# Relation sums: node tiles ranked on the chip by their visits, rows gathered per visit, and each tile's product placed behind the step by which the tile is sure to be whole

**Profiler page.** How to read it: one execution, slowest core, us unless ns; L and a number is a source line. 1 busy time by engine, 2 the same in 40 slices (tenths; PEclk the granted TensorE clock), 3 DMA queues, 4 the chain that set the end, 5 groups by cost and what they waited for, 6 DMA issues and landing times. The chain is left out here.

```text
span 2003.5 us, 30502 instructions
## 1 busy us (share of the span) xinstructions
PE 1568.2 (78%) x8780; PEld 1269.5 (63%) x8780; DVE 1265.1 (63%) x3688; ACT 699.5 (35%) x1576; POOL 1079.5 (54%) x1102
## 2 busy tenths in 40 slices
PE   1876668787777999999964566675658999977997
PEld 1444346555555777777754466575657999965776
DVE  7887888888888411212267767777785565555335
ACT  2010246667652322222224643333333222122221
POOL 0777777777750677777742077777777545000000
PEclk9887678988988899999977878888898999998999
DMA  5333334444433222332352655445456665301001
GB/s 172 88 89 106 90 110 122 130 126 129 127 86 85 45 68 80 79 103 79 86 180 34 197 158 157 145 147 163 145 169 200 207 207 195 118 1 48 1 4 61
DMA packets 165051, 227.12 MB, mean 113 GB/s; under 512 B 35764, under 2 KB 124118, under 8 KB 162070
## 3 DMA queue, kind: packets, MB, share of 16 engines
q0 software_dynamic: 47392, 105.58, 19.2%
q1 hardware_dynamic: 112864, 114.68, 17.9%
q10 hardware_dynamic: 4630, 4.90, 0.7%
HBM read 172.48 MB, written 105.03 MB: 139 GB/s over the span
## 5 line engine op out<-in xcount | busy, mean ns | idle before, releaser
L474 POOL DMA_INDIRECT edge_rows<-xn_table,edge_source x391 | 376.5, 963 | 263.3 <-issue 117.8
L474 POOL DMA_INDIRECT shared_space<-xn_table,edge_source x391 | 403.0, 1031 | 181.7 <-issue 106.5
L2136 PE MATMUL part<-coef,held 128*128 128x128 f32 x2368 | 347.2, 302 | 155.4 <-ACT held L2122 122.1
L2136 PEld LDWEIGHTS part<-coef,held 128*128 128x128 f32 x2368 | 336.8, 216 | 174.3 <-issue 133.3
L2177 DVE SCALAR_TENSOR_TENSOR window_sums<-window_sums,fine_keep,part 128x256 f32 x592 | 281.5, 475 | 190.7 <-PE part L2136 183.3
L773 PE MATMUL part<-shared_space,hot 128*128 x832 | 278.1, 474 | 98.4 <-DVE shared_space L1163 83.7
L2122 ACT ACTIVATE held<-edge_rows 128x256 f32 x592 | 195.7, 403 | 389.0 <-POOLq L467 224.1
L1501 POOL DMA_INDIRECT gall<-attention_table,attention_source x256 | 246.6, 963 | 86.5 <-issue 61.3
L773 PEld LDWEIGHTS part<-shared_space,hot 128*128 128x128 f32 x832 | 168.9, 228 | 159.8 <-issue 139.4
L1163 DVE TENSOR_TENSOR shared_space<-shared_space,part 128x257 f32 x416 | 174.6, 420 | 68.9 <-DVE shared_space L1163 39.8
L2162 DVE SCALAR_TENSOR_TENSOR coef<-iota,fine_target,slot_coefs 128x128 f32<-128x128 f32 x592 | 203.4, 345 | 6.8 <-PEq L1294 6.8
(11 more groups left out here) (468 smaller groups left out, 1925.4 us busy)
## 6 DMA issues: line engine op xcount, KB each, us to landing
basis_sums<-window_sums SPq DMA_DIRECT2D x74, 1024.0 KB
z<-basis_sums SPq DMA_DIRECT2D x21, 1024.0 KB, 5.3
expert_rows<-ys SPq DMA_DIRECT2D x20, 640.0 KB, 3.5
shared_space<-expert_rows SPq DMA_DIRECT2D x25, 512.0 KB, 6.0
W<-in_L_ffn_W SPq DMA_DIRECT2D x20, 512.0 KB, 4.8
gall<-attention_digits SPq DMA_DIRECT2D x32, 256.0 KB, 3.4
shared_space<-xn_table,edge_source POOLq DMA_INDIRECT x391
edge_rows<-xn_table,edge_source POOLq DMA_INDIRECT x391
```

The costliest lines, as they stand in the source:

```text
L474: pool.indirect_dma_start(rows[:, b % ring, 0:D], None, table, bass.IndirectOffsetOnAxis(ap=esrc[:, b:b + 1].bitcast(U32), axis=0)).then_i ...
L2136: mm = nc.tensor.matmul(part[n][:, c * P:(c + 1) * P], held[n][:, c * P:(c + 1) * P], coef[n][:, :, :].rearrange("p b w -> p (b w)"), star ...
```

**Timings so far.**

- median of 3 runs: 2002.2 us (2000.92 to 2005.3)
- the profiled execution's own time: 2005.26 us
- its span, first to last instruction: 2003.5 us
- TensorE / weight load / VectorE busy: 1568.2 / 1269.5 / 1265.1 us
- GpSimd / ScalarE busy: 1079.5 / 699.5 us
- first layer, its gathers: 47.9 to 586.8 us
- relation sums, from the first gather to the last sum: 1148.7 to 1756.7 us
- left products and transposes: 1758.5 to 1792.7 us
- router, and the wait for its experts' weights: to 1815.3 us
- experts and output: to 2003.5 us

**Computes.**

```python
def _L1_gnn_ref(h, src, dst, rel_type, norm, bases, w_comp):
    weight = jnp.einsum('rb,bio->rio', w_comp, bases)      # 32 relations, 8 bases, 256 x 256
    xw = jnp.einsum('ni,rio->nro', h, weight)
    msg = xw[src, rel_type] * norm
    out = jax.ops.segment_sum(msg, dst, num_segments=h.shape[0])
    return jax.nn.relu(out)
...
x = x + _L1_gnn_ref(_layernorm(x, axis=-1), src, dst, edge_type_32, edge_weight1, L1_gnn_bases, L1_gnn_w_comp)
x = x + _L1_ffn_ref(_layernorm(x, axis=-1)[None], ...)[0]
```

**Modification.**

1. **Visits.** A visit is a pair of a block and a node tile that it touches: 391 blocks give at most 415, and 416 (VISITS) are laid out. VectorE counts each tile's visits, ranks the tiles (fewest visits first, the 53-node tile always last), and lays visits out tile after tile in that order. TensorE selects, by one-hot products, each visit's targets, relations, weights, window bounds and sources. All this stands in the first five of the ten counting steps of the first layer. The selection for the relation slots (`choose(1, ...)`) goes from before the steps into the sixth; the five fine words follow in the sixth to tenth, one whole word a step.
2. **Gathers.** The relation sums gather 416 visits in place of 391 blocks.
3. **Products.** With tiles in rising order of visits, the first t + 1 hold at most (t + 1)/24 of all slots of the 24 full tiles, for any edges. `FLUSHED` becomes 3, 6, 9, 12 ... 66 for t = 0 to 21. Tile t's product stands in steps FLUSHED + 4 and + 5, one of its 16 parts behind each slot, and its update in step FLUSHED + 6. 22 tiles are mixed, 3 are left for `third_update`.
4. **Order of nodes.** Rank t stands for tile `node_tile[t]`, read into a register wherever X is touched in these two functions, and for the output, which is written tile by tile: 24 DMAs of 128 KB and the small one.

```diff
+SLOTS = EB + NT - 2 + (NT - 1) * (WT - 1)
+FLUSHED = [SLOTS * (t + 1) // (NT - 1) // STEP for t in range(NT - 1)]
+PER_PRODUCT = 2
+MIXED = range(0, NT - 3)
+ASKED, USED, TAKEN = 1, 4, 4 + PER_PRODUCT
-FLUSHED = (EB + WT - 1) // STEP
-MIXED = range(0, NT - ZT)
-ASKED, USED, TAKEN = FLUSHED + 1, FLUSHED + 4, FLUSHED + 5
...
             def read_back(t):
-                for i in (FLUSHED + t - 1, FLUSHED + t):
+                for i in (FLUSHED[t] - 1, FLUSHED[t]):
                     sp.wait_ge(flushed[i % 2], 16 * (i // 2 + 1) + 1)
...
-            gather_blocks(nc, pool, common, 1, esrc, table, rows, RING_T, release)
+            gather_blocks(nc, pool, common, past, VISITS, fine.visited, table, rows, RING_T, release)
...
-                t = mixed_at(i, USED)
-                if t is not None:
+                for half in range(PER_PRODUCT):
+                    t = mixed_at(i - half, USED)
+                    if t is None:
+                        continue
+                    q += half * STEP
...
-                    for o in range(q * K // STEP, (q + 1) * K // STEP):
+                    for o in range(q * K // (PER_PRODUCT * STEP), (q + 1) * K // (PER_PRODUCT * STEP)):
...
             def counting(h):
-                if h in (2, 4, 6):
-                    (window_targets, window_groups, window_blocks)[h // 2 - 1]()
+                if h == 1:
+                    rank_tiles()
+                    lay_out_tiles()
+                if h >= 2 and h != 3 and h < 9:
+                    {2: select_visits, 4: size_visits, 5: choose_visits, 6: window_targets, 7: window_groups, 8: window_blocks}[h]()
...
+            def visit_rows(j):
+                if j == 0:
+                    pe.wait_ge(visits_asked, SELECTED)
+                if j >= 2:
+                    pe.wait_ge(rows_copied, j - 1)
+                bank = (equal_ps, few_ps)[j % 2]
+                for lo, width, of in ((0, P, lambda o: edges.dst[:, o, :]), (P, P, lambda o: edges.rel[:, o, :]),
+                                      (2 * P, P, lambda o: edges.norm[:, o, :]), (3 * P, 2, lambda o: bounds[:, 1, 0:2, o])):
+                    for o in range(EC):
+                        mm = nc.tensor.matmul(bank[:, lo:lo + width], visit[:, o, j * P:(j + 1) * P], of(o), start=(o == 0), stop=(o == EC - 1))
+                mm.then_inc(words_ready, 1)
...
+            def visit_tables(h):
+                if h == 0:
+                    tiles_counted()
+                if h == 1:
+                    visits_ranked()
+                if h in (2, 3):
+                    visit_rows((h - 2) * 2)
+                    visit_rows((h - 2) * 2 + 1)
+                if h == 4:
+                    visit_sources()
+                    visits_started()
+                if h >= 5:
+                    fine_words(h - 5)
...
+            def choose_visits():
+                dve.wait_ge(visits_told, STARTS_TOLD)
...
+                choose(1, KT, moved[1])
...
-        GROUPS_Z = [MIXED, range(NT - ZT, NT)]
-        SUMS = [range(0, 11), range(11, NT - ZT), range(NT - ZT, NT)]
+        HELD = NT - len(MIXED)
+        GROUPS_Z = [MIXED, range(NT - HELD, NT)]
+        SUMS = [range(0, 11), range(11, NT - HELD), range(NT - HELD, NT)]
...
             for lo, hi in zip(cuts, cuts[1:]):
-                sp.wait_ge(out_ready, hi)
-                sp.dma_start(out[lo * P:hi * P, :].rearrange("(t p) d -> p t d", p=P), XN[:, lo:hi, :]).then_inc(out_done, 16)
+                to = tiles_of_nodes(nc, sp, fine, lo, hi)
+                for t in range(lo, hi):
+                    sp.wait_ge(out_ready, t + 1)
+                    sp.dma_start(full[to[t - lo]].rearrange("o p d -> p (o d)"), XN[:, t, :]).then_inc(out_done, 16)
```

More of the change, by code:

```diff
@@ L450, in slots @@
         if n % TURNS == 0:
[L451 removed]
+            last = min(n + TURNS, groups - lead // GROUP)
             held[:] = counts(nc, pool, spent[0:1, n:last], 1, most)
@@ L556, in sum_neighbours @@
         index, minus1, one = att.lane, sb("sort_minus1", [P, 1]), sb("sort_one", [P, 1])
-        gtotal, gtiles, gend, gstart, gsome, node = (sb(f"sort_{n}", [P, NT]) for n in ("total", "tiles_sum", "end", "start", "some", "node"))
+        gtotal, gtiles, gend, gstart, gsome = (att.pay[:, :, :].rearrange("p t w -> p (t w)")[:, n * NT:(n + 1) * NT] for n in range(PW))
+        node = sb("sort_node", [P, NT])
         some_passed, firsts = spare[:, 3 * GT + SORT * NT + P:][:, 0:P + 1], sb("sort_firsts", [P, 2])
@@ L742, in fine_words, with tiles_counted @@
-            def fine_words(w, js):
+                return mm
+            every_fourth(part[0:1, 0, :], 0).then_inc(words_ready, 1)
+            def tiles_counted():
+                pe.wait_ge(visits_asked, COMPARED)
+                pe.wait_ge(words_used, 1)
+                for j in range(EC):
+                    mm = nc.tensor.matmul(few_ps[:, 0:2 * NT].rearrange("p (n t) -> p n t", n=2), ones[:, :], compared[:, :, j, :],
+                                          start=(j == 0), stop=(j == EC - 1))
+                mm.then_inc(visits_told, 1)
@@ L2203, in _, with third_update @@
                 step(i)
-            for t in MIXED:
-                if TAKEN + t >= STEPS:
-                    updated(t)
-                    measured(t)
             link.wait()
-def third_update(nc, common, a, X, iota, ident, ones, third, out):
+def third_update(nc, common, a, X, iota, ident, ones, fine, third, out):
     var_ready, std_ready = common.var_ready, common.std_ready
```

367 lines of the change are left out of this document (242 added, 125 removed).

**Forecast.** In the relation sums GpSimd's gathers set the pace until about 1533 us, then TensorE's products; the first layer's counting steps are tighter. Front +21, relation sums -51, left products -6, output -1: -37, 1968 us profiled, 1966 median (8 in 10: 1949 to 1992).

**Outcome.** Run time went down by 1.2%.

The changed kernel takes **1977.8 us** (median of 5 runs, 1974.7 to 1991.6) against 2005.3 us for the kernel before on the same chip: ratio **0.9875**, 95% interval 0.985 to 0.99, so 1.25% faster. The prediction was 1966 (1949 to 1992). Sign and range held, and so did the mechanism of the relation sums; the gain is 27.5 us where 36 were forecast.

What follows compares the result with a forecast made beforehand.

Steps and rivals of the forecast that it cites:

- Gathers' pace: Relation sums: 416 gathers at 1.303 us, the last starting 541 us after the first, with no loss in pace.
- Tail: Relation sums after the last gather: landing and some 20 slots take 17 us (12 to 26); whole stage -51 us.
- Left products: After the relation sums: three tiles' products left in place of four, 27.5 us where 34.2 were; -6 us.
- Output: End of the kernel: three of the last four full tiles leave earlier, against five more register reads; -1 us (-3 to +2).
- Front, VectorE: First layer's counting steps: the tables' wide and small instructions on VectorE delay the slots; +16 us.
- Front, TensorE: First layer's counting steps: TensorE's blocks of table products stall VectorE; +12 us (4 to 18).
- What the front gives back: First layer: TensorE's 6.6 us of waiting for landed groups is saved as GpSimd gets ahead; -6.6 us.
- The front costs little: Rival, counting steps: idle time of VectorE, TensorE and GpSimd takes up most tables, +6 for +21; 1951 us, chance 0.15.
- TensorE at the lower clock: Rival, relation sums, steps 7 to 71: TensorE becomes the bound at 1.2 GHz; slower, 2015 us, chance 0.08.
- Gathers lose pace: Rival, relation sums: GpSimd waits at each third step for copies or landings, 26 us; 1992 us, chance 0.18.
- It doesn't do what it says: Rival, relation sums: reads arrive late, products fill no gaps, gain about the front's cost; 2002 us, chance 0.04.

Runs made afterwards that it cites:

- again: The changed kernel without any edit, run and profiled a second time: 1977.1 us, ratio 0.985, span 1973.8.
- after: The changed kernel's first profile: profiled execution 1991.62 us, span 1989.6; the median of its runs is 1977.8 us.
- e9: The changed kernel with 16 more VectorE instructions of 592 columns, eight each before counting steps 4 and 6: 1992.0 us, ratio 0.9922.
- e10: The changed kernel with each of the 64 TensorE products that bring dst, rel, norm and bounds to the visits issued twice: 1995.6 us, ratio 0.994.
- e6: The changed kernel with 36 of the 48 products of 128 columns for the visits' rows left out (output wrong): 1974.5 us, ratio 0.9835.
- e8: The changed kernel with TensorE's table products issued in three pieces between a counting step's slots, not one block at its end: 1975.5 us, ratio 0.984.
- e5: The kernel before, with the relation slots' selection in the sixth counting step and whole fine words in steps 6 to 10, no visits: 2012.8 us, ratio 1.0031.
- e2: The changed kernel with the products late, one a step in steps 53 to 73, ranked visits kept, 4 tiles left over: 2048.5 us, ratio 1.0199.
- e7: The changed kernel with GpSimd's register reads of the spent slots 16 values at a time in place of 8: 1991.0 us, ratio 0.992.
- e11: The changed kernel with GpSimd's register reads of the spent slots 4 values at a time in place of 8: 1973.1 us, ratio 0.9826.

**Why the prediction was nearly right.**

By its own steps, against the profile of again (the sum was for a profiled execution; -37 predicted, -29.7 measured; the forecast of the median, 1966, also took off 3.1 us for a profiled execution that stood above the median of three runs, but with five runs the median before is 2005.3, that of the profiled execution itself):

- *Gathers' pace* (541 us): 544.5, and 551.7 in the first profile; +3.5 to +10.7. In again it is 398.9 us of gathers, 126.4 of usual gaps, 11.8 behind register reads, 4.2 in other waits for landings and 3.2 in other gaps; in after the reads are 16.3. I had no term for reads beyond the mean pace. They were in that pace: up to 1520 us before, the gaps behind reads are 8.3 us in 285 gathers, which is 12.1 for 415. And I misread: its three waits of GpSimd for ScalarE, 6.8 us, are the gaps before the gathers at 1212.5, 1380.4 and 1504.6, each the first behind a read, so they were no sign of copies that come late.
- *Tail* (17 after the last gather's start and 1 more): 1732.7 - 1716.0 = 16.7, and 18.8. Right.
- *Left products* (-6): -4.6 and -5.1. The chain itself was right to 0.1 and 0.4 us; the rest is small steps after it, 0.75 us of them a register read on VectorE's queue that I had not counted.
- *Output* (-1): +0.6 and +1.5. Within its bounds. The chain that ended last runs over VectorE's last tiles, and in it stand register reads of 1.18 and 0.59 us; the tiles that leave earlier win nothing, since the end hangs on the last one.
- *Front, VectorE* (+16): 107.1 us busy up to the end of the last chunk against 93.3, +13.8; e9 shows that such work is paid in full. The term was 2 us too large.
- *Front, TensorE* (+12): VectorE's wait for it rises from 0.8 us to 10.0 or 15.4, so +9 to +15. e10 shows the term's nature; e6 and e8 show that what can be had back from it is smaller than I wrote before them.
- *What the front gives back* (-6.6): **the step that failed.** I took off all 6.6 us that TensorE had waited for landed groups, and by the end of the layer nothing had come back. From the last chunk to the last gather of the first layer it was 586.8 - 170.0 = 416.8 us, and it is 416.9, and 416.4 in again, 416.7 in e6, 416.7 in e9, 416.5 in e10. Whatever the delay, the rest took the same time. TensorE's wait for landed groups did vanish in the 110 us behind the last chunk, but its wait for VectorE rose in its place (28.2 us before, from 170 to 280; 34.7 in after, from 200 to 310; 31.6 in again, from 193 to 303). Of the 6.6 us only some 3 had reached VectorE: it stood still for 2.43 us before the sum at 178.30, and for 0.2 us more than usual before each of the next three. From the last chunk to the long reduction behind these sums VectorE took 11.9 us before and takes 10.5 in again, 1.4 less, since a part of the tables' work now stands there. That rest is gone by the last gather; which instructions take it I have not followed. GpSimd did run up to the end of its ring in the counting steps, where it waited 31.0 us in 9 waits for TensorE (after).

The rows for the step that failed, VectorE before, then in again:

```profile
169.96 1.22 DVE L1057 TENSOR_TENSOR gall<-attention_dst,iota 128x1024 bf16<-128x1024 f32 x1
...
178.30 0.42 DVE L1163 TENSOR_TENSOR shared_space<-shared_space,part 128x257 f32 x1 [2.43 <-PE part L773]
...
181.82 6.81 DVE L1186 TENSOR_REDUCE sort_total<-slot_coefs 128x25 f32<-128x6400 bf16 x1
```

```profile
193.12 1.22 DVE L1218 TENSOR_TENSOR gall<-attention_dst,iota 128x1024 bf16<-128x1024 f32 x1
...
203.59 6.81 DVE L1350 TENSOR_REDUCE target_pay<-slot_coefs 128x25 f32<-128x6400 bf16 x1
```

So the front is +21 + 6.6 = +27.6 by the other terms, and 27.4 was measured in the first profile (chunk and last gather alike), 22.8 to 23.1 in again. In again TensorE's term came out smaller (+9.2 for +12), with the granted clock at 0.87 and not 0.84, and the smaller VectorE term adds to it: that the front of again lies within 2 us of the +21 is luck, since two terms that were too large stand against the 6.6 us that did not come. The overall error in again, 7.3 us, is 1.8 front + 2.5 relation stage + 1.4 products + 1.6 output: four small ones of the same sign.

The rivals. *The front costs little*: out, by e5, e9 and e10. *TensorE at the lower clock*: out. The granted clock from 1200 to 1500 us rose from 0.88 to 0.93, with 1.00 in single stretches that have pauses, and e2, with the products where TensorE has no pauses, is the slower one. The Trainium skill (TensorE: Matmul & The Clock Gate, HAM oscillation — how this bites in real kernels) would have the clock fall back again and again in such a stretch. The trace agrees in part: in the relation sums 0.88 to 1.00 stood beside 6 to 7 us of pauses in 50, so the clock does fall back at times, but not at each pause, and TensorE, with pauses left throughout, never became the bound. The fall shows at the start of the visits' block in the counting steps, behind a pause of 1.60 us: the granted clock was 0.59 from 101.2 to 103 us and 1.00 from 103 to 106, and the first four products (x8 in the row) lasted 1.73 us, the next four 1.06. After, timeline of TensorE (start us, us, what):

```profile
101.28 1.73 PE L818 MATMUL equal_ps<-edge_dst,sort_bases 128*128 128x128 f32 x8
102.84 1.06 PE L818 MATMUL equal_ps<-edge_rel,sort_bases 128*128 128x128 f32 x8
```

*Gathers lose pace*: 3.5 to 10.7 us of the 26 were lost, but not by its mechanism. Waits for landings away from reads are 4.2 us, no wait for copies longer than the usual 0.30 us stands away from a read, and most of what varies is behind register reads. *It doesn't do what it says*: out by e2.

What stays open: what makes a group land early or late, and so hides a register read or shows it; why single loads took 1.5 and 2.0 us where the others took 0.57; and why the granted clock in the counting steps is 0.84 in some executions and 0.87 in others of the same code. No run leaves out the bounds checks, though they are three quarters of a read of eight values (8 x 0.23 of 2.4 us); `counts` asks for them and `registers`, its sister, does not.

**What to carry to other kernels.**

When an engine idles in one stretch and is the bound in the next, moving its work across can be worth much more than it costs: here 71 us between late and early products, as long as the order of the inputs lets work be finished early. The preparation that makes this possible is paid in full where it stands in a stretch in which two engines are near their limits by turns, so look for an idle stretch for it first. And a wait that vanishes from a profile is a gain only if nothing ran beneath it: take the time from one fixed instruction to another, before and after, not the sum of the waits. A wait's name deserves the same care: look at what the queue did just before it, as the gaps in ScalarE's name show that were register reads.

**What the runs showed of the hardware.**

- Reading values into GpSimd's registers, with a bounds check for each, occupied its queue for 1.2 us for 4 values, 2.4 for 8 and 4.7 for 16 in the relation sums: a load of 0.33, 0.57 or 1.06 us and 0.23 us a check. In after and again a read of 8 values whose load took 0.57 us showed nothing while two gathers stood in front; with fewer in front, gaps of up to 3.5 us stood behind it. Each of e7's reads of 16 left 2.2 to 4.9 us. In the first layer, from another tile, the loads took 0.95, 1.83 and 3.60 us. The Trainium skill (Runtime: NRT & Kernel Launch, Instruction fetch mechanics) states some 200 ns for each register loaded. The trace agrees in the first layer (1.83 / 8 = 0.23 us), and not in the relation sums (0.57 / 8 = 0.07).

The loads on GpSimd's queue, of e11, after and e7 (first layer, then relation sums):

```profile
L135 POOLq TENSOR_LOAD <-shared_space x24: 503/949/993, 65.4 to 601.8; - x24
L135 POOLq TENSOR_LOAD <-slots_spent x25: 316/326/961, 1194.1 to 1696.3; - x25
...
L135 POOLq TENSOR_LOAD <-shared_space x12: 1388/1830/1867, 65.5 to 582.6; - x12
L135 POOLq TENSOR_LOAD <-slots_spent x13: 332/570/1997, 1195.1 to 1707.9; - x13
...
L135 POOLq TENSOR_LOAD <-shared_space x6: 3158/3598/3635, 65.9 to 537.6; - x6
L135 POOLq TENSOR_LOAD <-slots_spent x7: 329/1058/2197, 1195.3 to 1706.7; - x7
```

- In the visits' block four float32 products of 128 columns start 104.63 - 103.74 = 0.89 us ahead of what follows, and four of 2 columns 105.44 - 104.63 = 0.81: 0.22 and 0.20 us each, so narrow products are not cheap.

```profile
103.74 1.06 PE L818 MATMUL equal_ps<-edge_norm,sort_bases 128*128 128x128 f32 x8
104.63 0.95 PE L818 MATMUL equal_ps<-block_bounds,sort_bases 128*128 128x2 f32 x8
105.44 1.14 PE L818 MATMUL few_ps<-edge_dst,sort_bases 128*128 128x128 f32 x8
```

- Single gathers of 128 rows kept a median of 0.95 us with 0.30 us between them while 1 MB reads ran beside them, in after from 1500 to 1550 us at a DMA share of 0.65 and 209 GB/s.
